# One attention map exp(S1)/csum + S1 per key tile, split into a high and a low part, in place of two separate operands

### What is the reference?

```python
xn = x / jnp.maximum(jnp.linalg.norm(x, axis=-1, keepdims=True), 1e-12)
sim = jnp.einsum('bnd,bmd->bnm', xn, xn) / TEMP
sim = jax.nn.softmax(sim, axis=-1)              # S1
sim = sim + jax.nn.softmax(sim, axis=-2)        # S1 + exp(S1) / column sum
x_neg = jnp.einsum('bnm,bmd->bnd', sim, x)
y = x - SCALE * x_neg                           # then a layer norm
```

### What was edited?

VectorE makes one map per key tile, `am` = exp(S1) * (1/csum) + S1, in one scalar_tensor_tensor operation where it made `gx` before (`attention_map` for `expm1_tile`). ScalarE rounds the map instead of S1 (`ahi`) and GpSimd takes the remainder of the map (`alo`). TensorE makes three matmuls for each half of a tile instead of four. The rounded u/csum (`yhi`) on ScalarE, the running sum `y_part` on VectorE with its closing matmul, and the copy of its result are gone. S1's buffers are now released by the map and not by the low part; the order of the pieces on the engines follows the longer chain from S1 to the matmuls. The diff, cut to its core (the rest of the reordering is of the same kind):

```diff
                 def attend(g, k):
 
-                    pe.wait_ge(s_s_hi, T * g.n + k + 1)
-                    pe.wait_ge(s_s_lo, T * g.n + k + 1)
+                    pe.wait_ge(s_a_hi, T * g.n + k + 1)
+                    pe.wait_ge(s_a_lo, T * g.n + k + 1)
                     pe.wait_ge(s_u_lo, T * g.n + k + 1)
-                    pe.wait_ge(s_y_hi, T * g.n + k + 1)
-                    pe.wait_ge(s_g_tile, T * g.n + k + 1)
                     if k == 0:
                         pe.wait_ge(s_xneg, NH * g.n)
-                    r = k % 2
+                    vhi, vlo = uhi[k % 2][:], ulo[k % 2][:]
                     for h in range(NH):
-                        mm(half(ps_att, h), uhi[r][:], half(s1hi[r], h), start=(k == 0), stop=False)
-                        mm(half(ps_att, h), uhi[r][:], half(s1lo[r], h), start=False, stop=False)
-                        mm(half(ps_att, h), ulo[r][:], half(s1hi[r], h), start=False, stop=False)
-                        m = mm(half(ps_att, h), yhi[r][:], half(gx[r], h), start=False, stop=(k == T - 1))
+                        mm(half(ps_att, h), vhi, half(ahi[k % 2], h), start=(k == 0), stop=False)
+                        mm(half(ps_att, h), vhi, half(alo[k % 2], h), start=False, stop=False)
+                        m = mm(half(ps_att, h), vlo, half(ahi[k % 2], h), start=False, stop=(k == T - 1))
                     m.then_inc(s_att_ps, 1)
...
-
-                def misc_ysum():
-                    nonlocal reader
-
-                    pe.wait_ge(s_y_part, T * w.n + T)
-                    pe.wait_ge(*reader)
-                    reader = (s_ysum, w.n + 1)
-                    mm(ps_misc[:, 0:1], y_part[:], ones[:], start=True, stop=True).then_inc(s_ysum_ps, 1)
...
                 def exp_s(g, t):
                     act.wait_ge(s_s_tile, T * g.n + t + 1)
-                    act.wait_ge(s_g_tile, count(T * g.n + t - 1))
+                    act.wait_ge(s_a_tile, count(T * g.n + t - 1))
                     nc.scalar.activation(fx[t % 2][:], s1[t % 2][:], ACT.Exp,
                                          accum_out=csum[g.par][:, t:t + 1]).then_inc(s_f_tile, 1)
 
-                def round_s(g, t):
+                def round_a(g, t):
+                    act.wait_ge(s_a_tile, T * g.n + t + 1)
                     act.wait_ge(s_att_ps, count(T * g.n + t - 1))
-                    nc.scalar.copy(s1hi[t % 2][:], s1[t % 2][:]).then_inc(s_s_hi, 1)
-
-                def round_u_and_y(g, k):
-
-                    r = k % 2
-                    n = T * g.n + k
+                    nc.scalar.copy(ahi[t % 2][:], am[t % 2][:]).then_inc(s_a_hi, 1)
+
+                def round_u(g, k):
                     act.wait_ge(s_u_tokens, g.n + 1)
-                    act.wait_ge(s_att_ps, count(n - 1))
-                    nc.scalar.copy(uhi[r][:], u[g.par][:, k, :]).then_inc(s_u_hi, 1)
-                    act.wait_ge(s_ci, n + 1)
-                    nc.scalar.activation(yhi[r][:], u[g.par][:, k, :], ACT.Identity,
-                                         scale=ci[g.par][:, k:k + 1]).then_inc(s_y_hi, 1)
+                    act.wait_ge(s_att_ps, count(T * g.n + k - 1))
+                    nc.scalar.copy(uhi[k % 2][:], u[g.par][:, k, :]).then_inc(s_u_hi, 1)
 
                 def rb_copy(h):
                     act.wait_ge(s_rb_ps, NH * v.n + h + 1)
                     act.wait_ge(s_s_tile, T * v.n)
                     nc.scalar.copy(half(rbc, h), ps_misc[:]).then_inc(s_rb, 1)
 
-                def ysum_copy():
-                    act.wait_ge(s_ysum_ps, w.n + 1)
-                    act.wait_ge(s_xneg, NH * w.n)
-                    nc.scalar.copy(ysum[:], ps_misc[:, 0:1]).then_inc(s_ysum, 1)
-
                 def xneg_copy(h):
-                    act.wait_ge(s_ysum, w.n + 1)
                     act.wait_ge(s_att_ps, T * w.n + T)
                     act.wait_ge(s_xnegt_ps, NH * w.n)
-                    nc.scalar.activation(half(xneg, h), half(ps_att, h), ACT.Identity,
-                                         bias=ysum[:]).then_inc(s_xneg, 1)
+                    nc.scalar.copy(half(xneg, h), half(ps_att, h)).then_inc(s_xneg, 1)
 
                 def out_copy(h):
                     act.wait_ge(s_out_ps, NH * q.n + h + 1)
...
-                    round_s(w, T - 1)
+                    round_u(w, T - 2)
+                    round_a(w, T - 2)
                 if o:
                     z_round(0)
-                if w:
-                    round_u_and_y(w, T - 1)
                 if v:
                     exp_s(v, 0)
+                if w:
...
@@ -816,13 +779,11 @@
                 if c:
                     exp_sim(1)
                 if v:
-                    round_s(v, 0)
...
-                def low_s(g, t):
-                    pool.wait_ge(s_s_hi, T * g.n + t + 1)
+                def low_a(g, t):
+                    pool.wait_ge(s_a_hi, T * g.n + t + 1)
                     pool.wait_ge(s_att_ps, count(T * g.n + t - 1))
-                    nc.gpsimd.tensor_tensor(s1lo[t % 2][:], s1[t % 2][:], s1hi[t % 2][:].bitcast(F32),
-                                            ALU.subtract).then_inc(s_s_lo, 1)
+                    nc.gpsimd.tensor_tensor(alo[t % 2][:], am[t % 2][:], ahi[t % 2][:].bitcast(F32),
+                                            ALU.subtract).then_inc(s_a_lo, 1)
 
                 def expert_tree(g, t):
 
...
@@ -957,7 +917,7 @@
                     expert_tree(q, T - 2)
                     expert_add(q, T - 2)
                 if w:
-                    low_s(w, T - 1)
+                    low_a(w, T - 2)
                 if v:
 
                     pool.wait_ge(s_x1t, NH * v.n + NH)
@@ -966,15 +926,14 @@
                         ALU.add).then_inc(s_x1b, 1)
                 if q:
                     expert_tree(q, T - 1)
-
-                if v:
-                    low_s(v, 0)
+                if w:
+                    low_a(w, T - 1)
                 if a:
                     pool.wait_ge(s_gve, a.n + 1)
                     inv_sqrt(grs[:], gve[:]).then_inc(s_grs, 1)
 
                 if v:
-                    low_s(v, 1)
+                    low_a(v, 0)
...
-                    dve.wait_ge(s_s_lo, count(T * v.n + k - 1))
                     dve.wait_ge(s_f_tile, count(T * v.n + k - 1))
+                    dve.wait_ge(s_a_tile, count(T * v.n + k - 1))
                     V.tensor_tensor(s1[k % 2][:], es[:, k, :], rbc[:], ALU.mult).then_inc(s_s_tile, 1)
 
-                def expm1_tile(g, k):
+                def attention_map(g, k):
 
                     n = T * g.n + k
                     dve.wait_ge(s_f_tile, n + 1)
                     V.reciprocal(ci[g.par][:, k:k + 1], csum[g.par][:, k:k + 1]).then_inc(s_ci, 1)
-                    dve.wait_ge(s_att_ps, count(n - 1))
-                    V.tensor_scalar(gx[k % 2][:], fx[k % 2][:], -1.0, None, ALU.add).then_inc(s_g_tile, 1)
+                    dve.wait_ge(s_a_lo, count(n - 1))
+                    dve.wait_ge(s_ci, n + 1)
+                    V.scalar_tensor_tensor(out=am[k % 2][:], in0=fx[k % 2][:], scalar=ci[g.par][:, k:k + 1],
+                                           in1=s1[k % 2][:], op0=ALU.mult, op1=ALU.add).then_inc(s_a_tile, 1)
 
                 def low_u(g, k):
-
-                    r = k % 2
-                    n = T * g.n + k
-                    dve.wait_ge(s_u_hi, n + 1)
-                    V.tensor_tensor(ulo[r][:], u[g.par][:, k, :], uhi[r][:].bitcast(F32),
+                    dve.wait_ge(s_u_hi, T * g.n + k + 1)
+                    V.tensor_tensor(ulo[k % 2][:], u[g.par][:, k, :], uhi[k % 2][:].bitcast(F32),
                                     ALU.subtract).then_inc(s_u_lo, 1)
-
-                def sum_key(g, k):
-
-                    n = T * g.n + k
-                    cik, uk = ci[g.par][:, k:k + 1], u[g.par][:, k, :]
-                    dve.wait_ge(s_ci, n + 1)
-                    dve.wait_ge(s_u_tokens, g.n + 1)
-                    if k == 0:
-                        dve.wait_ge(s_ysum_ps, g.n)
-                        V.tensor_scalar(y_part[:], uk, cik, None, ALU.mult).then_inc(s_y_part, 1)
-                    else:
-                        dve.wait_ge(s_y_part, n)
-                        V.scalar_tensor_tensor(out=y_part[:], in0=uk, scalar=cik, in1=y_part[:],
-                                               op0=ALU.mult, op1=ALU.add).then_inc(s_y_part, 1)
 
                 def attention_residual(h):
 
...
@@ -1243,8 +1188,7 @@
                     dve.wait_ge(s_rb_ps, NH * v.n)
                     V.reciprocal(rinv[:], rsum[v.par][:]).then_inc(s_rinv, 1)
                 if w:
-                    expm1_tile(w, T - 2)
-                    sum_key(w, T - 2)
...
                     conv_out(b, 1)
                 if w:
+                    attention_map(w, T - 1)
+
+                if v:
+                    scale_rows(0)
+                if w:
                     low_u(w, T - 2)
-                    expm1_tile(w, T - 1)
-
-                if v:
```

(144 more changed lines are left out.)

3 lines of the change are left out of this document (removed).

### What did one profiled run look like?

How to read it: one execution, slowest core, us unless ns; L and a number is a source line. 1 busy time by engine, 2 the same in 40 slices (tenths; PEclk the granted TensorE clock), 3 DMA queues, 4 the chain that set the end, 5 groups by cost and what they waited for, 6 DMA issues and landing times. The chain is left out here.

```text
span 2760.4 us, 38085 instructions
## 1 busy us (share of the span) xinstructions
PE 2179.3 (79%) x9600; PEld 1668.6 (60%) x9600; DVE 2514.5 (91%) x5738; ACT 1523.3 (55%) x3105; POOL 1914.1 (69%) x1608
## 2 busy tenths in 40 slices
PE   5878887888878888888788788788887888877655
PEld 4656666666656666666666666566665666655444
DVE  3579999999999999999999999999999999999973
ACT  1666655555655555655565565555565555556421
POOL 1356777777767777777777777776776777777755
PEclk9899999989999999999999999999999999999876
DMA  1000000000000000000000000000000000000000
GB/s 46 14 8 9 16 12 12 16 8 15 16 15 12 12 16 8 15 16 12 12 15 8 16 15 16 12 12 8 15 16 15 12 12 8 9 8 9 8 8 16
DMA packets 15463, 36.27 MB, mean 13 GB/s; under 512 B 2256, under 2 KB 2792, under 8 KB 15336
## 3 DMA queue, kind: packets, MB, share of 16 engines
q1 hardware_dynamic: 15336, 35.02, 3.5%
HBM read 18.24 MB, written 16.78 MB: 13 GB/s over the span
## 5 line engine op out<-in xcount | busy, mean ns | idle before, releaser
L932 POOL TENSOR_TENSOR prod<-prod 128x512 f32<-128x512 f32 (+2 forms) x768 | 762.1, 992 | 198.8 <-DVE prod L1202 158.6
L923 POOL TENSOR_TENSOR s1lo<-s,s1hi 128x1024 fp32r<-128x1024 f32 x256 | 621.3, 2428 | 307.9 <-ACT s1hi L694 275.1
L694 ACT CAST s1hi<-s 128x1024 fp32r<-128x1024 f32 x256 | 268.0, 1048 | 414.5 <-PE ps_att L437 414.5
L689 ACT ACTIVATE fx<-s 128x1024 f32<-128x1024 f32 x256 | 270.6, 1057 | 255.4 <-DVE s L1082 255.2
L445 PE MATMUL ps_ffn<-ewhi,zhi 128*128 128x512 f32 x512 | 248.5, 485 | 196.0 <-DVE prod L1202 193.6
L1082 DVE TENSOR_TENSOR s<-es,rbc 128x1024 f32<-128x1024 f32 x256 | 372.6, 1456 | 3.0 <-issue 2.7
L1202 DVE TENSOR_TENSOR prod<-ps_ffn,gate 128x1024 f32<-128x1024 f32 x256 | 309.9, 1211 | 27.1 <-PE ps_ffn L447 20.1
L683 ACT ACTIVATE es<-ps_sim 128x1024 f32<-128x1024 f32 x256 | 260.1, 1016 | 24.8 <-PE ps_sim L406 24.8
L445 PEld LDWEIGHTS ps_ffn<-ewhi,zhi 128*128 128x128 f32 x512 | 106.6, 208 | 260.9 <-DVE prod L1202 148.1
L1111 DVE SCALAR_TENSOR_TENSOR y_part<-u,ci,y_part 128x128 f32<-128x128 f32 x224 | 263.8, 1178 | 0.0
L418 PE MATMUL ps_conv<-gnhi,cwhi 128*128 128x512 f32 x576 | 246.6, 428 | 12.1 <-issue 10.7
(11 more groups left out here) (135 smaller groups left out, 5413.8 us busy)
## 6 DMA issues: line engine op xcount, KB each, us to landing
xc<-x SPq DMA_DIRECT2D x32, 512.0 KB, 3.2
out<-yv SPq DMA_DIRECT2D x64, 256.0 KB, 2.0
es<-conv_w SPq DMA_DIRECT2D x1, 576.0 KB
es<-expert_w SPq DMA_DIRECT2D x1, 512.0 KB
ident<-identity SPq DMA_DIRECT2D x1, 64.0 KB
gmat<-group_mean SPq DMA_DIRECT2D x1, 64.0 KB
lnw<-ln_w SPq DMA_DIRECT2D x1, 64.0 KB
lnb<-ln_b SPq DMA_DIRECT2D x1, 64.0 KB
```

The costliest lines, as they stand in the source:

```text
L689: nc.scalar.activation(fx[t % 2][:], s1[t % 2][:], ACT.Exp, accum_out=csum[g.par][:, t:t + 1]).then_inc(s_f_tile, 1)
L694: nc.scalar.copy(s1hi[t % 2][:], s1[t % 2][:]).then_inc(s_s_hi, 1)
L923: nc.gpsimd.tensor_tensor(s1lo[t % 2][:], s1[t % 2][:], s1hi[t % 2][:].bitcast(F32), ALU.subtract).then_inc(s_s_lo, 1)
L932: add(p[:, 0:n], p[:, 0:n], p[:, n:2 * n], ALU.add).then_inc(s_tree, 1)
```

### How long did it take before?

| | |
|---|---|
| time, median of 3 (lowest to highest) | 2761.98 us (2761.62 to 2765.76) |
| span of the profiled execution | 2760.4 us |
| VectorE (DVE) busy | 2514.5 us, 91%, 5738 instructions |
| TensorE (PE) busy | 2179.3 us, 79%, 9600 matmuls |
| GpSimd (POOL) busy | 1914.1 us, 69%, 1608 instructions |
| ScalarE (ACT) busy | 1523.3 us, 55%, 3105 instructions |
| mean granted TensorE clock | 0.917 of full speed |

### Did it help?

The edit cost 14.9% of the run time.

The changed kernel takes 3177.77 us (median of 4, 3169.47 to 3179.65) against 2762.76 us (2761.62 to 2765.76) beside it: 1.149 times the time before, interval 1.148 to 1.151, so about 415 us slower.

The account below looks back on a forecast made before the run. VectorE, 91% busy, was taken to set the pace. From 2762 us, 180 came off (within 150 to 211 for sum less map) and 105 of returning waiting went on: 2687 us, 8 times in 10 between 2605 and 2765 us.

Parts of the forecast that it names:

- three terms on VectorE: On VectorE: running sum gone, 273.5 us; map dearer than gx, 63 to 123 us; some 105 us of waiting comes back.
- that wash: Chain from S1 to the matmuls (exp, map, rounding, remainder): a few added waits, roughly offset by the shorter matmul passes.
- The argument that VectorE sets the pace: VectorE, 91% busy over the span, sets the pace; what the change takes off it should shorten the span.
- The sum's term: VectorE's running sum goes, 273.5 us; of about 185 us waiting behind GpSimd, over half, some 105 us, comes back.
- The map's term: On VectorE the map replaces gx (974 ns on average): 0.25 to 0.48 us more per tile, 63 to 123 us.
- The other side: VectorE: all the sum's waiting returns, 0.33 us work saved per tile, map 0.5 us dearer: about 2805 us; slower 0.14.

### Why was the prediction wrong?

The prediction was 2687 us, faster with a chance of 0.82; the kernel takes 3177.77 us. It summed three terms on VectorE (the running sum gone, the map dearer than exp(S1) - 1, part of the sum's waiting behind GpSimd coming back) and set the longer chain against the shorter matmul pass as a wash. Of the 491 us between forecast and result about 343 are that wash. The rest lies in the sizes of the terms on VectorE: the sum's removal saved 79 us less than reckoned, and the map cost some 67 us more than the middle of its range.

**The main cause, which the prediction held for nothing.** The step that failed is "a longer chain may add a few waits, which the shorter matmul passes roughly offset". Splitting the map, which is ready late, where S1 was split before costs about 343 us of the 415 us, together with the new order of the lists and the spared matmuls: with VectorE's whole part of the change but the old early split of S1, the kernel took 2834.52 us; the change takes 3177.77 us. Before, rounding and remainder needed S1 alone and ran well ahead: ScalarE's rounding waited 414.5 us in all until TensorE had freed its buffer, and the median remainder was done 7.1 us before its matmuls began:

```profile
ACT s1hi L694 <- PE ps_att L437: 414.5, 65, 11.9
```

Now they need exp(S1), its sum, the reciprocal and the map, each with its place in an engine's list, and in 218 of 256 tiles the matmuls begin within 0.2 us of the end of GpSimd's remainder: TensorE stood waiting for it. TensorE takes its list in order, and the change left the attention matmuls at their old places in it, so it stood idle 662.7 us ahead of the attention matmuls (17.8 us before), and bias, convolution and expert products queued behind them. VectorE, whose recorded time had fallen by 125 us, waited 448 us longer for those three. That this is the mechanism is shown by order alone: with the attention matmuls of six of eight key tiles placed later in TensorE's list and every instruction kept, the time fell by 254 us to 2923.69 us, and the three waits from 522 to 68 us. Moving two remainders forward in GpSimd's list alone gave 89 us, so a part of the lateness is that list's order; how much of it the longer chain would make in the best order was not measured. The kernel with TensorE's moves still takes 89 us more than the 2834.52 us. These are waits and not work of VectorE, which idles 120 us more there and is busy 28 us less. TensorE still stands 299.3 us ahead of the attention matmuls, 133.7 us of it ahead of tile 3 and 83.0 us ahead of tiles 6 and 7, which were not moved. That this accounts for the whole 89 us is likely and not shown.

**The argument that VectorE sets the pace.** In the kernel before this is borne out: with the sum left out, VectorE's recorded time fell by 150 us and the kernel's by 89 us. The prediction took it to hold after the change too and counted only what VectorE executes. Three quarters of the span busy after the change, where it had been 91%, shows that it no longer held: 2389.6 us of recorded time, 125 us less, sat in a span 417 us longer.

**The sum's term.** The running sum took 273.5 us of VectorE's recorded time; the prediction held some 185 us of that to be waiting behind GpSimd, let "over half" of it, 105 us, come back and so valued the removal at about 168 us. With the sum alone left out the kernel took 2674.48 us for 2763.63: 89 us. Longer instructions took 124 us back, not far from the 105 us: the low part of u grew by 53.6 us and the normalised residual by 51.6 us, with the same work. What the prediction lacked are the other 62 us, by which VectorE's idle time, its waits for other engines, grew. The Trainium skill, SBUF — State Buffer, section "Who interferes with whom", says that a VectorE instruction with two SBUF inputs and a GpSimd instruction that reads SBUF exclude one another for a whole instruction. The trace agrees: in the kernel with VectorE's part alone a low part of u, two inputs of 128x128, begun at 1422.34 took 2.06 us, until 1424.40, as GpSimd's remainder of S1, from 1421.88, ended at 1424.25; where it meets no subtraction of GpSimd the same operation takes 0.28 us (at 1408.44 in the kernel before). The timeline of VectorE and then that of GpSimd in that kernel:

```profile
1422.34 2.06 DVE L1082 TENSOR_TENSOR ulo<-u,uhi 128x128 fp32r<-128x128 f32 x1
```

```profile
1421.88 2.37 POOL L905 TENSOR_TENSOR s1lo<-s,s1hi 128x1024 fp32r<-128x1024 f32 x1
```

GpSimd's instructions remain when one of VectorE's goes, so others of VectorE meet them.

**The map's term.** Predicted 63 to 123 us more than exp(S1) - 1; measured 160 us, by the kernel with VectorE's part alone (2834.52 us) less the one without the sum (2674.48 us), which differ in the map and in a wait of the scaling until the map has read S1. The row went to 406.9 us against 249.2 us before, 158 us more: 1589 ns each, where the prediction took at most 1456 ns from the scaling. Idle time of 27.5 us in all, 0.11 us each, between the reciprocal and the map, which waits for its result, comes on top; the prediction had left it out.

**The other side.** The strongest way to slower was put at 2805 us by all of the sum's waiting coming back, with a map 0.5 us dearer. For VectorE's part that came near: alone it gives 2834.52 us, with a map 0.63 us dearer (160 us over 256 tiles). The forecast had named the case, and all ways to a slower kernel together had 0.14. It had no way to 3177.77 us.

**The clock.** The granted clock fell from 0.917 to 0.837. After TensorE had waited 6.86 us for a remainder it stood at 0.50, the lower of its two levels, 1.2 GHz: the attention matmuls of that tile followed one another at 0.43 us, in the kernel before at 0.23 us, with 1.00 granted (1391 to 1393). The stretch of these matmuls after (us, busy times of TensorE, its weight loads, VectorE, ScalarE and GpSimd, then the granted clock):

```profile
1510.00:1513.00 3.00, 3.00 (x8) 2.31 (x9) 0.00 (x0) 0.00 (x0) 0.00 (x0) 0.50 0.00 0
```

It rose to 0.862 when only the order changed, so it follows the waits here. The lower clock in turn lengthens the matmuls behind a wait: TensorE was busy 2267.6 us with 9024 matmuls, which at the mean of the kernel before, 0.227 us, would take 2049 us, 219 us less (an estimate). How much of the 343 us that makes was not measured apart.

### What carries over to other kernels?

When a change moves an operand's making behind another step, look up in the list of its consumer what stands behind it: an engine that takes its list in order passes the delay on to work that has nothing to do with the change, and the busiest engine starves while it does less. Read a row's waiting apart from its work before you count a removal as a gain; a wait for a neighbour that stays busy goes to other instructions, and what is left can turn into idle time. Move the consumers back in their list together: with the gate bias alone moved ahead of one tile's attention matmuls its wait fell from 258.8 to 14.7 us, but the kernel's time by only 33 us, as the next pieces came late instead. Measure every combination: two reorderings that gave 254 and 89 us alone took together 54 us more than the first by itself.

### What was not expected of the hardware?

273.5 us of recorded time taken off VectorE gave 89 us: 124 us came back as longer instructions of unchanged work and 62 us as idle time. Between a reciprocal of 128x1 and the map that takes it as its scalar, with a semaphore wait in between, VectorE stood idle about 0.11 us each time, 27.5 us over 256 tiles.
